# Float32r views for the transposes of an expert tile, with the activations moved to a second buffer by DMA

## The edit

The silu result and the product are now written into one buffer, `act`, the product in place. A DMA issued by ScalarE copies all of `act` (128x896) into `actr`, which is declared float32r; the same is done for `xrow` by its load from DRAM. The identity gets a float32r declaration too, with a float32 view for the other users. The seven act transposes and the four row transposes of a tile read float32r operands. The repeated copies of the last 32 columns become three where there were four, one of them being the product itself. The transposes wait for the copy, and the silu of the next tile waits for it too before `act` is written again; VectorE's wait for the transposes goes away.

```diff
-            ident=keep("ident", [P, P]),
+            identr=keep("ident", [P, P], F32R),
...
+        t["ident"] = t["identr"][:].bitcast(F32)
...
-        xrow = sb("xrow", [P, DM])
+        xrow = sb("xrow", [P, DM], F32R)
...
-        silu, act = sb("silu", [P, FF]), sb("act", [P, AC * P])
+        act, actr = sb("act", [P, AC * P]), sb("actr", [P, AC * P], F32R)
...
-                    last = nc.tensor.transpose(tX[:, c * P:(c + 1) * P], xrow[:, c * P:(c + 1) * P], ident[:])
+                    last = nc.tensor.transpose(tX[:, c * P:(c + 1) * P].bitcast(F32R), xrow[:, c * P:(c + 1) * P],
+                                               t["identr"][:])
...
             def transpose_act(n):
 
-                pe.wait_ge(actA, n)
-                pe.wait_ge(actB, n)
+                pe.wait_ge(act_moved, n * 16)
                 for c in range(AC):
                     bank, o = (tA, c * P) if c < 3 else (tB, (c - 3) * P)
-                    last = nc.tensor.transpose(bank[:, o:o + P], act[:, c * P:(c + 1) * P], ident[:])
+                    cols = slice(c * P, (c + 1) * P) if c < AC - 1 else slice(FF, FF + 3 * FLAST)
+                    last = nc.tensor.transpose(bank[0:cols.stop - cols.start, o:o + P].bitcast(F32R), actr[:, cols],
+                                               t["identr"][:])
...
-                    a.wait_ge((actA, actB)[part], n)
+                    a.wait_ge(act_moved, n * 16)
                 f0, f = (0, FA)[part], (FA, FB)[part]
-                s.activation(silu[:, f0:f0 + f], (hA1, hB1)[part][:, 0:f], ACT.Silu).then_inc((siluA, siluB)[part], 1)
+                s.activation(act[:, f0:f0 + f], (hA1, hB1)[part][:, 0:f], ACT.Silu).then_inc((siluA, siluB)[part], 1)
+
+            def move_act(n):
+                a.wait_ge(actA, n + 1)
+                a.wait_ge(actB, n + 1)
+                a.dma_start(actr[:].bitcast(F32), act[:]).then_inc(act_moved, 16)
...
                     if fetch:
                         load_rows(n + 2)
+                move_act(n)
                 if before:
                     store_y(n)
...
-                if not isinstance(n, int) or n:
-                    d.wait_ge(aT_done, n)
                 f0, f = (0, FA)[part], (FA, FB)[part]
                 if part:
                     f -= FLAST
-                    four = [P, P // FLAST, FLAST]
-                    v.tensor_tensor(act[:, FF - FLAST:].rearrange("p (r c) -> p r c", c=FLAST),
-                                    silu[:, FF - FLAST:FF].unsqueeze(1).to_broadcast(four),
-                                    hB3[:, f:f + FLAST].unsqueeze(1).to_broadcast(four), ALU.mult)
-                v.tensor_tensor(act[:, f0:f0 + f], silu[:, f0:f0 + f], (hA3, hB3)[part][:, 0:f], ALU.mult)\
+                    more = [P, P // FLAST - 1, FLAST]
+                    v.tensor_tensor(act[:, FF:].rearrange("p (r c) -> p r c", c=FLAST),
+                                    act[:, FF - FLAST:FF].unsqueeze(1).to_broadcast(more),
+                                    hB3[:, f:f + FLAST].unsqueeze(1).to_broadcast(more), ALU.mult)
+                v.tensor_tensor(act[:, f0:f0 + f], act[:, f0:f0 + f], (hA3, hB3)[part][:, 0:f], ALU.mult)\
                     .then_inc((actA, actB)[part], 1)
```

More of the change, by code:

```diff
@@ L736, in _ @@
             pool.wait_ge(consts, 2)
-            g.affine_select(out=ident[:], in_=ident[:], compare_op=ALU.not_equal, fill=1.0, base=0,
+            g.affine_select(out=t["identr"][:], in_=ident[:], compare_op=ALU.not_equal, fill=1.0, base=0,
                             pattern=[[-1, P]], channel_multiplier=1).then_inc(consts, 1)
@@ L1057, in experts_block @@
         siluA, siluB, actA, actB = sem("siluA"), sem("siluB"), sem("actA"), sem("actB")
+        act_moved = sem("act_moved")
         aT_done, aT_hi, aT_lo = sem("aT_done"), sem("aT_hi"), sem("aT_lo")
@@ L1238, in load_rows @@
             def load_rows(n):
-                a.dma_start(xrow[:], xg_d[bass.ds(n * P, P), :]).then_inc(row_loaded, 16)
+                a.dma_start(xrow[:].bitcast(F32), xg_d[bass.ds(n * P, P), :]).then_inc(row_loaded, 16)
             def hi_xT(n):
```

## The computation

```python
h1 = jnp.einsum('th,efh->tef', xt, w1)      # h = 512, f = 800, 8 experts
h3 = jnp.einsum('th,efh->tef', xt, w3)
act = jax.nn.silu(h1) * h3
expert_out = jnp.einsum('tef,ehf->teh', act, w2)
y = jnp.einsum('te,teh->th', w_full, expert_out)   # the best 2 of 8 experts per token
```

## The kernel as it stood

| what | value |
|---|---|
| median of 3 runs | 1002.66 us (999.02 to 1004.2) |
| span of the profiled execution | 994.9 us |
| PE busy in the span | 924.4 us, 93% |
| PEld (weight loads, overlapping PE) | 805.9 us, 81% |
| DVE busy | 414.2 us, 42% |
| ACT busy | 326.9 us, 33% |
| POOL busy | 488.0 us, 49% |
| mean granted clock of TensorE | 0.986 |

### Profiler output for the unedited kernel

The page is one execution under the profiler, slowest core; times in us unless marked ns, Lnnn a source line. Parts: engine busy times, 40 slices in busy tenths (PEclk is TensorE's granted clock), DMA queues, the critical chain, the costliest instruction groups (busy, mean ns, idle before and its releaser), DMA issues. The chain is left out here.

```text
span 994.9 us, 17826 instructions
## 1 busy us (share of the span) xinstructions
PE 924.4 (93%) x5592; PEld 805.9 (81%) x5593; DVE 414.2 (42%) x740; ACT 326.9 (33%) x905; POOL 488.0 (49%) x347
## 2 busy tenths in 40 slices
PE   3699997899999999999999999999979899899877
PEld 2477775899999999999999999999967687677655
DVE  6835883512221222122222212221216864983793
ACT  4315662422221222122212222221215544552483
POOL 3505760570921912909309275450005775776675
PEclk9899999899999999999999999999999999999999
DMA  9303547351531521534314344231005025112311
GB/s 340 107 19 138 202 182 273 125 177 32 170 107 42 171 95 45 179 95 152 125 38 168 103 139 138 67 102 42 22 32 170 22 65 190 42 42 95 117 44 64
DMA packets 41824, 111.35 MB, mean 112 GB/s; under 512 B 4864, under 2 KB 9984, under 8 KB 41792
## 3 DMA queue, kind: packets, MB, share of 16 engines
q1 hardware_dynamic: 22128, 64.52, 19.1%
q0 software_dynamic: 7280, 23.86, 7.1%
q10 hardware_dynamic: 12384, 22.55, 6.9%
HBM read 81.03 MB, written 29.88 MB: 111 GB/s over the span
## 5 line engine op out<-in xcount | busy, mean ns | idle before, releaser
L86 PE MATMUL bank<-whi,xTh 128*128 x624 | 218.8, 351 | 3.5 <-DVE xTl L1319 3.5
L88 PE MATMUL bank<-whi,xTl 128*128 x624 | 215.5, 345 | 0.0
L87 PE MATMUL bank<-wlo,xTh 128*128 x624 | 215.0, 345 | 0.0
L1078 POOL CAST whi<-shared 128x1536 fp32r<-128x1536 f32 (+2 forms) x49 | 67.5, 1378 | 237.3 <-PE bank L1203 197.0
L1314 DVE TENSOR_TENSOR act<-silu,bank 128x384 f32<-128x384 f32 x78 | 43.0, 551 | 301.8 <-PE bank L1190 301.7
L1085 POOL TENSOR_TENSOR wlo<-shared,whi 128x1536 fp32r<-128x1536 f32 (+1 forms) x42 | 150.9, 3593 | 3.4
L1256 ACT ACTIVATE silu<-bank 128x384 f32<-128x384 f32 x78 | 39.4, 505 | 275.1 <-PE bank L88 275.1
L86 PEld LDWEIGHTS bank<-whi,xTh 128*128 128x128 f32 x624 | 118.2, 189 | 6.3 <-issue 4.2
L87 PEld LDWEIGHTS bank<-wlo,xTh 128*128 128x128 f32 x624 | 118.3, 190 | 2.5
L88 PEld LDWEIGHTS bank<-whi,xTl 128*128 128x128 f32 x624 | 117.8, 189 | 0.6
L86 PE MATMUL bank<-whi,aTh 128*128 x234 | 95.4, 408 | 3.0 <-DVE aTh L1329 3.0
(11 more groups left out here) (245 smaller groups left out, 1728.8 us busy)
## 6 DMA issues: line engine op xcount, KB each, us to landing
shared<-in_experts SPq DMA_DIRECT2D x28, 768.0 KB, 4.3
shared<-in_experts SPq DMA_DIRECT2D x14, 832.0 KB, 4.4
xrow<-dispatched_rows ACTq DMA_DIRECT2D x39, 256.0 KB, 2.7
expert_rows<-ysb ACTq DMA_DIRECT2D x39, 256.0 KB, 2.0
xb<-in_x SPq DMA_DIRECT2D x4, 1024.0 KB, 8.2
first_raw<-in_experts SPq DMA_DIRECT2D x4, 768.0 KB, 8.7
res<-in_x SPq DMA_DIRECT2D x12, 256.0 KB, 3.8
out<-res SPq DMA_DIRECT2D x12, 256.0 KB, 2.3
```

The lines of the kernel that those rows point to most:

```text
L86: nc.tensor.matmul(out, hi, rhi, start=first, stop=False)
L87: nc.tensor.matmul(out, hi, rlo, start=False, stop=False)
L88: return nc.tensor.matmul(out, lo, rhi, start=False, stop=last)
L1078: return eng.activation(dst, src, ACT.Copy) if eng is nc.scalar else eng.tensor_copy(dst, src)
```

## Timing with the edit

Run time went down by 1.1%.

The changed kernel takes 989.0 us (median of 4 runs, 988.0 to 990.5) against 1000.8 us for the kernel before in the same comparison: a ratio of 0.9892, 95% interval 0.987 to 0.9915. It is faster by about 1.1%, a little over half of what was forecast.

What follows compares the result with a forecast made beforehand. The prediction took TensorE to bound the expert stage. From 1002.7 us it subtracted 19.5 us for the 429 float32r transposes, with the copy expected in time, giving 983 us, range 974 to 1007, faster with chance 0.66.

Steps and rivals of the forecast that it cites:

- main term: Eleven transposes per tile, 429 in all, on float32r operands: 24 us saved by the matmul model, four fifths kept, 19.5 us.
- TensorE's own stream sets the time of the expert stage: Expert stage: TensorE runs without idle gap in the tile shown, so only what shortens or delays its stream counts.
- The saving per transpose, 45 ns: Act and row transposes: float32r saves 56 ns per 128 columns, four fifths kept because the block load may not hide.
- The pass itself: Moving pass on TensorE: float32r modelled at 394 ns per 512 columns against 618 ns, a difference of 56 ns per 128.
- the copy of the activations is in time: Copy of 458 KB per tile: wanted 7.4 us after it can be issued, should land in time even sharing queues.
- In the last tile: Last tile of the expert stage: the copy is nearly exposed, costing a microsecond at most.
- ScalarE's wait for the copy and the work shed on VectorE do not matter: Each tile: ScalarE, issuing the copy, waits there anyway; the vector work shed was off TensorE's path; no time priced.
- float32r transposes of 128 columns take twice as long: All 429 transposes: twice as long in float32r form adds 48 us, 1050 us in all; slower had chance 0.14.
- the operand type has no effect: All transposes: their 272 ns already is the short duration, time stays about 1003 us; within half a per cent, 0.20.

## Afterwards

### Why the prediction was right in direction and twice too large in the main term

**The main cause.** The kernel got faster (989.0 us against 1000.8 us, ratio 0.9892) because TensorE, which has no idle gap in the steady tiles of the expert stage, spends 85 ns instead of 109 ns on most transposes, and 60 to 66 ns on the first two of a group, once their operands are float32r. With only the operand type set back to float32, and the copy and the in-place product kept, the kernel took 998.3 us, which cannot be told from before (999.6 us in that comparison, ratio 0.9986, interval 0.997 to 1.0002). With float32r operands and no copy (VectorE writes the product into the float32r buffer itself), it took 987.2 us.

**That TensorE's own stream sets the time of the expert stage: right.** The steady period of a tile fell from 14.36 to 14.06 us. Over 36 tiles that is 10.8 us, near the measured gain of 11.8 us. How near is in part luck: between the two profiled executions the stage gives back 1.2 us in one late tile, 1.5 us in its tail and 1.2 us at its start, and their spans, 994.9 and 988.2 us, differ by only 6.7 us.

**The saving per transpose, 45 ns: this is the term that failed.** The prediction took 56 ns from the difference between float32 and float32r matmuls of 512 columns, and kept four fifths of the 24 us that this makes (19.2 us, which it took as 19.5) because the load of a 128x128 block might not hide behind a shorter pass. The load does not hide, and costs more than a fifth: most steps fell from 109 to 85 ns, by 24 ns. With the quicker first two steps and a slower way out of a group (71 ns to the next matmul, where it was 29 ns) the eleven transposes save 0.16 + 0.07 = 0.23 us per tile, 21 ns each and 9 us over 39 tiles, where 19.5 us were forecast. That the load is the limit was shown by halving it: with half the columns loaded and all rows moved the steps fell to 60 ns, the tile to 13.86 us and the kernel to 979.1 us. With half the rows moved and all columns loaded the steps between equal transposes stayed at 83 to 87 ns, a weaker test, since a load starts only 3 ns ahead of its transpose there, against 36 ns. The pass itself was priced about right: 512-column float32r matmuls start 227 to 237 ns apart, 57 to 59 ns per 128 columns. With the larger of pass and load as the price of a transpose, the saving comes to (109 - 85) ns x 429 transposes = 10 us, near the 9 us.

The Trainium skill, page "TensorE: Matmul & The Clock Gate", section "LDWEIGHTS (loading the stationary operand)", says that a load is timed by its columns and not by its rows; the two versions agree (60 ns with half the columns, 83 to 87 ns with half the rows). The Trainium skill, same page, section "Back-to-back issue gap", says that in a stream of load and matmul pairs both set the spacing, and gives about 81 ns for 128 moving columns; the 85 ns measured here lie beside it. For 512 columns it gives about 131 ns, where the float32r matmuls here are 227 to 237 ns apart, so for these operands the measured steps decide.

**That the copy of the activations is in time: right in 38 tiles of 39.** It was expected to land within the 7.4 us that it has. The median copy landed after 3.1 us. One met the weight loads of the next expert and landed after 8.4 us; TensorE waited 0.9 us and that tile took 15.26 us, 1.2 us too long. In the last tile, where a microsecond at most was allowed for it, TensorE did not wait for the copy. Without the copy no tile is late. The Trainium skill, page "DMA: Bandwidth & Descriptors", section "Issuing engines are not separate DMA queues", says that transfers of different issuers run on the same 16 engines and interleave; the DMA share of 0.83 to 0.92 in those 8 us, with loads from one engine's queue and the copy from another's, agrees.

**That ScalarE's wait for the copy and the work shed on VectorE do not matter: right.** With VectorE's wait for the transposes put back and the copy gone, the period is 14.06 us too.

**The two ways to another result that the prediction named did not occur.** One was that float32r transposes of 128 columns take twice as long: they are quicker than float32 ones (85 against 109 ns). The other was that the operand type has no effect.

**What was not in the prediction.** The 512-column products of the down projection run 0.06 us per tile faster (3.96 to 3.89 us), about 2.5 us in all that nobody forecast and that brought the time nearer to the forecast. They do so in the version with float32 views (3.90 us) and in the one without the copy, whose product is not written in place (3.89 us). So neither the operand type, the copy nor the product in place makes it; the shorter last chunk or where the buffers now lie may, which was not tried. Against it stands the tail: the last down projection ended 9.9 us after the one before it, where it was 8.4 us. In the changed kernel the granted clock is 0.50 there, 1.2 GHz, from 730.3 us for 3.4 us, after TensorE has waited 3.2 us for the last low parts (the windows of 3 us cut this stretch in two):

```profile
726.00:729.00 3.00, 1.14 (x10) 1.00 0.23 87
729.00:732.00 3.00, 1.68 (x4) 0.71 0.00 0
732.00:735.00 3.00, 3.00 (x11) 0.72 0.00 0
735.00:738.00 3.00, 1.48 (x7) 1.00 0.00 1
```

In the kernel before, the same wait of 3.0 us was followed by a clock of 1.00:

```profile
739.00:742.00 3.00, 3.00 (x14) 1.00 0.00 0
```

The version without the copy has the long tail too (9.8 us), and so has the one with float32 views (9.9 us), so neither the copy nor the operand type makes it. Nor is it shown that the change does: one execution of each kernel was profiled, and that of the kernel before had a mean clock of 0.986, above each of its 13 timed executions (0.978 to 0.985).

### What to carry to other kernels

Price a transpose on TensorE as two things that run side by side, the load of the block and the pass over it: a cheaper pass gains only down to the load, here 85 ns for 128 columns, whatever the difference between the types is in wide matmuls. Before one moves an operand by DMA only to change its type, look at the largest landing time near other bulk loads and not at the median: 3.1 us became 8.4 us once in 39. Where the exact bits are not needed, writing the float32r buffer directly gives the same gain without the copy (987.2 us here).

### What the runs showed of the hardware that was not expected

Going from a transpose with 128 rows to one with 64 rows stalls TensorE: the first step took 152 ns where equal ones take 60 to 87 ns. The load of the 64-row block started only 0.32 us after the load before it, with 0.18 us of idle between them, and not beside the matmul in front of it. Two such groups per tile, with the return to full height, made the tile 14.51 us, 0.45 us longer than with full transposes, although less moves. Fewer rows are no saving where the heights alternate.

In a group of float32r transposes the first two steps are 60 to 66 ns and only the later ones 85 ns. The loads have a lead at first and lose it: the first starts 172 ns ahead of its transpose, beside the wide matmul in front, the second 57 ns, the later ones 36 ns.
